# Casting the first pass of feed-forward weights on VectorE and ScalarE, keeping 14 blocks in SBUF, and moving five waits

## What was changed

- The first 72 blocks are loaded as fp32 by SyncE's queue, 1 MB halves into a staging buffer of four; VectorE casts one half of a block, ScalarE the other, into a window of 4. From block 72 on the window is a ring of 6, two of whose places lie in the old staging buffer.
- The gate's chunks are dealt out as 105 over the first step and 23 over the next 41 blocks. After them, 14 `d2` blocks are loaded once, in the second step, into `wbig` and other tiles that have come free, and stay for the steps after.
- The load of the query projection's weight waits until the kept blocks in `wbig` have been used in the last step.
- Moved waits: GpSimd ends a phase by a small memset and not by a drain; the 16 last pieces get room of their own and are loaded together; the store of the last gate tile goes back into the loop; in the projection phase VectorE does `rope` ahead of `finish` and `empty_x`; the bias of the exponential is a constant.

```diff
-NW = (7, 4)
+NW = (4, 4)
+RING = (6, 4)
 GATE_FROM = 12
+GATE_LAST = 112
+KEPT = range(18, 32)
 def cast_block(f, L):
-    return f == 0 and (L < FIRST or L >= NBLK - 8)
+    return f == 0 and L >= NBLK - 8
...
         elif L < FIRST:
-            upto = L - GATE_FROM + 1
+            upto = -(-105 * (L - GATE_FROM + 1) // (FIRST - GATE_FROM))
         else:
-            upto = 60 + -(-(total - 60) * (L - FIRST + 1) // 160)
+            upto = 105 + -(-(total - 105) * (L - FIRST + 1) // (GATE_LAST - FIRST + 1))
...
+                stg = sc2.enter_context(nc.sbuf_tensor("stg", [128, 4, 2048], F32))
+            stgb = sb1("stgb", [128, 4, 2, 2048], BF16)
...
+        def wait_unit(e, L, a):
+            u = 2 * L + a
+            e.wait_ge(d_unit[u % 4], 16 * (u // 4 + 1))
+            if L >= NW[0]:
+                e.wait_ge(p_win, L - NW[0] + 1)
+            if L - NW[0] >= 8:
+                wait_stored(e, L - NW[0])
...
+                def load_units(L):
+                    for a in range(2):
+                        u = 2 * L + a
+                        if L >= 2:
+                            e.wait_ge((v_cast, a_cast)[a], L - 1)
+                        e.dma_start(stg[:, u % 4, :], block_fp32(L)[:, a, :]).then_inc(d_unit[u % 4], 16)
+                def store(L):
+                    e.wait_ge(v_cast, L + 1)
+                    e.wait_ge(a_cast, L + 1)
+                    e.dma_start(block_bf16(L), home(f, L)).then_inc(d_dst[L % NW[0]], 16)
...
+                        if f == 0 and step[1] + 4 < FIRST:
+                            load_units(step[1] + 4)
+                        if f == 0 and 8 <= step[1] + 2 < FIRST:
+                            store(step[1] + 2)
+                        for L in LOADS_AT[f][step[1]]:
+                            load(L)
...
+            def cast(L):   # ScalarE
+                wait_unit(e, L, 1)
+                e.activation(home(0, L)[:, 1, :], stg[:, (2 * L + 1) % 4, :], AF.Identity).then_inc(a_cast, 1)
...
+                def cast(L):   # VectorE
+                    wait_unit(e, L, 0)
+                    e.tensor_copy(home(0, L)[:, 0, :], stg[:, (2 * L) % 4, :]).then_inc(v_cast, 1)
+                    if f == 0 and kind == "block" and key + 2 < FIRST:
+                        cast(key + 2)
...
-                        if q == NT * 4 - 1:
-                            e.wait_ge(p_g, NT * 4)
-                            e.dma_start(wbig[:, :, :], qkv_[:, :, :]).then_inc(d_wb, 16)
+                e.wait_ge(p_win, 8 + 64 * (KSTEPS - 1) + 32 + KEPT[7] + 1)
+                e.dma_start(wbig[:, :, :], qkv_[:, :, :]).then_inc(d_wb, 16)
...
+        def end_phase_pool(e, k):
+            e.memset(lnt[:, 0:1], 0.0).then_inc(phase, 1)
+            e.wait_ge(phase, 5 * k)
...
-                for q in range(8):
+                for q in range(16):
                     load_piece(q)
                 for q in range(16):
                     store_piece(q)
-                    if q + 8 < 16:
-                        load_piece(q + 8)
...
                 for n in range(NT + 1):
+                    if n:
+                        e.wait_ge(g_rms, n)
+                        rope(n - 1, 0)
+                        rope(n - 1, 1)
                     if n + 2 < NT:
                         finish(n + 2)
                     if n + 1 < NT:
                         empty_x(n + 1)
-                    if n:
-                        e.wait_ge(g_rms, n)
-                        rope(n - 1, 0)
-                        rope(n - 1, 1)
```

More of the change, by code:

```diff
@@ L46 @@
 FIRST = 72
-NW = (7, 4)
+NW = (4, 4)
+RING = (6, 4)
 GATE_FROM = 12
+GATE_LAST = 112
+KEPT = range(18, 32)
+PART = len(KEPT) // 2
 def block(L):
@@ L61, in cast_block, with kept @@
 def cast_block(f, L):
-    return f == 0 and (L < FIRST or L >= NBLK - 8)
+    return f == 0 and L >= NBLK - 8
+def kept(f, L):
+    stage, ks, i = block(L)
+    return KEPT.index(i) if f == 0 and stage == "d2" and ks and i in KEPT else None
 def chain_steps():
@@ L110, in window_loads, with load_plan @@
 def window_loads():
-    out, counts = {}, {}
+    out, before = {}, {}
+    counts = {}
     for f in range(2):
+        last, r = {}, 0
         for L in range(NBLK):
-            key = L % NW[f], cast_block(f, L)
-            counts[key] = counts.get(key, 0) + 16
-            out[f, L] = L % NW[f], key[1], counts[key]
-    return out
-WIN = window_loads()
+            if kept(f, L) is not None:
+                continue
+            if L < FIRST:
+                slot = L % NW[f]
+            else:
+                slot = r % RING[f]
+                r += 1
+            before[f, L] = last.get(slot)
+            last[slot] = L
+            if f == 0 and L < FIRST:
+                continue
+            key = slot, cast_block(f, L)
+            counts[key] = counts.get(key, 0) + 16
+            out[f, L] = slot, key[1], counts[key]
+    return out, before
+WIN, SLOT_BEFORE = window_loads()
+def load_plan(f):
+    at = {L: [] for L in range(-1, NBLK)}
+    todo = [L for L in range(FIRST if f == 0 else 0, NBLK)
+            if kept(f, L) is None or block(L)[1] == 1]
+    for L in range(-1, NBLK):
+        while todo:
+            before = SLOT_BEFORE.get((f, todo[0]))
+            if kept(f, todo[0]) is not None:
+                ready = L > GATE_LAST
+            else:
+                ready = (f == 1 or L >= FIRST - 2) if before is None else before <= L
+            if not ready:
+                break
+            at[L].append(todo.pop(0))
+    return at
+LOADS_AT = [load_plan(f) for f in range(2)]
 def thought_uses():
@@ L297, in build_nc @@
         pw = sb("pw", [128, 2])
-        ebias = sb("ebias", [128, 1])
         sA = sb("sA", [128, NT, 2])
@@ L338, in build_nc @@
             gbrow = sb1("gbrow", [1, D], BF16)
-            xt = sb1("xt", [128, 2, D])
+            with ExitStack() as sc2:
+                stg = sc2.enter_context(nc.sbuf_tensor("stg", [128, 4, 2048], F32))
+            stgb = sb1("stgb", [128, 4, 2, 2048], BF16)
+            with ExitStack() as sc2:
+                xt = sc2.enter_context(nc.sbuf_tensor("xt", [128, 2, D], F32))
+            xtb = sb1("xtb", [128, 2, 2, 2048], BF16)
             xn = sb1("xn", [128, D], BF16)
@@ L382, in build_nc @@
             encT = sb3("encT", [128, 2, NH, 512], BF16)
-            kr = sb3("kr", [128, 2, T], BF16)
-            vr = sb3("vr", [128, 2, TT, HD], BF16)
+            with ExitStack() as sc2:
+                kr = sc2.enter_context(nc.sbuf_tensor("kr", [128, 2, T], BF16))
+                vr = sc2.enter_context(nc.sbuf_tensor("vr", [128, 2, TT, HD], BF16))
+            xb = sb3("xb", [128, 8, 512])
             qr = sb3("qr", [128, 2, 4, 4, 128], BF16)
@@ L418, in build_nc @@
         v_bsel = sem("v_bsel")
-        d_win = [sem(f"d_win{i}") for i in range(max(NW))]
-        d_winh = [sem(f"d_winh{i}") for i in range(max(NW))]
+        d_win = [sem(f"d_win{i}") for i in range(RING[0])]
+        d_winh = [sem(f"d_winh{i}") for i in range(RING[0])]
+        d_unit = [sem(f"d_unit{i}") for i in range(4)]
+        d_kept = [sem(f"d_kept{i}") for i in range(2)]
+        v_cast = sem("v_cast")
+        a_cast = sem("a_cast")
         d_dst = [sem(f"d_dst{i}") for i in range(NW[0])]
@@ L477, in build_nc @@
         d_xo = [sem(f"d_xo{i}") for i in range(2)]
-        d_tr = [sem(f"d_tr{i}") for i in range(8)]
-        d_to = [sem(f"d_to{i}") for i in range(8)]
+        d_tr = [sem(f"d_tr{i}") for i in range(4)]
+        d_to = sem("d_to")
         p_s = sem("p_s")
@@ L514, in wait_slot @@
         def wait_slot(e, f, L):
-            before = L - NW[f]
+            before = SLOT_BEFORE[f, L]
+            if before is None:
+                return
             e.wait_ge(p_win, f * NBLK + before + 1)
@@ L520, in wait_slot, with home @@
                 wait_stored(e, before)
+        def home(f, L):
+            i = kept(f, L)
+            if i is None:
+                slot = WIN[f, L][0] if (f, L) in WIN else L % NW[f]
+                return spaces[f]["win"][:, slot, :, :] if slot < NW[f] else stgb[:, slot - NW[f], :, :]
+            if i < 8:
+                return wbig[:, 2 * i:2 * i + 2, :]
+            if i == 8:
+                return sg[:, :, :]
+            if i == 9:
+                return xfm[:, :, :, :].rearrange("p n k t -> p n (k t)")
+            return xtb[:, i - 10, :, :] if i < 12 else stgb[:, i - 10, :, :]
+        def wait_unit(e, L, a):
[5 more added lines that the diff above has]
+                wait_stored(e, L - NW[0])
         def wait_stored(e, L):
@@ L541, in piece @@
         def piece(q):
-            return xa[:, (q % 8) // 4, (q % 4) * 512:(q % 4) * 512 + 512]
+            return xa[:, q // 4, (q % 4) * 512:(q % 4) * 512 + 512] if q < 8 else xb[:, q - 8, :]
         def end_phase(e, k):
             e.drain().then_inc(phase, 1)
+            e.wait_ge(phase, 5 * k)
+        def end_phase_pool(e, k):
+            e.memset(lnt[:, 0:1], 0.0).then_inc(phase, 1)
```

(90 more changed lines are left out.)

## What the kernel has to compute

```python
x = x + 0.5 * ffn(layernorm(x))      # the weights are the same in both ffn
x = x + attention(layernorm(x))      # 16 query heads, 4 key/value heads, RMS norm, RoPE
x = x + 0.5 * ffn(layernorm(x))

def ffn(x):                          # x: [sequences, 2048, 2048], fp32
    x_norm = layer_norm(x, in_gamma, in_beta)
    thought = x_norm[:, -1, :] @ agg_w + agg_b          # one row per sequence
    for _ in range(4):
        t = layer_norm(thought, pn_gamma, pn_beta)
        t = gelu(t @ d1_w + d1_b)                       # 2048 -> 8192
        thought = thought + (t @ d2_w + d2_b)           # 8192 -> 2048
    broadcast = (thought @ bc_w + bc_b)[:, None, :]
    gate = sigmoid(x @ gate_w + gate_b)                 # every row
    return layer_norm(x + gate * broadcast, out_gamma, out_beta)
```

## Where the time went without the edit

| | before |
|---|---|
| time, median of 3 runs | 5176.2 us (5118.81 to 5200.16) |
| the profiled execution, its time | 5119.66 us |
| its span, slowest of 8 cores | 5118.6 us (5071.0 to 5118.6) |
| TensorE matmul, busy | 3857.7 us (75%) |
| VectorE, busy | 2745.6 us (54%) |
| ScalarE, busy | 2212.7 us (43%) |
| GpSimd, busy | 447.1 us (9%) |
| moved by DMA | 1042.74 MB, mean 204 GB/s |
| landing of a converted `d1` block | 63.7 us |
| landing of a `d1` block from its bf16 copy | 10.9 us |

### One profiled run, no edit

One profiled execution on the slowest core, in us unless ns is written; L12 is line 12 of the kernel. 1 busy time (PEld: TensorE's weight loads), 2 busy tenths in 40 slices (PEclk: granted clock), 3 DMA queues, 4 the chain that ended last, 5 costly groups with the idle time before them and its releaser, 6 DMA issues.

```text
span 5118.6 us, 67920 instructions; the slowest of 8 cores (5071.0 to 5118.6 us)
## 1 busy us (share of the span) xinstructions
PE 3857.7 (75%) x20616; PEld 1585.6 (31%) x20616; DVE 2745.6 (54%) x3386; ACT 2212.7 (43%) x3206; POOL 447.1 (9%) x950
## 2 busy tenths in 40 slices
PE   0465656777721789888868998988898989599887
PEld 0122222222300344444423433333333333243333
DVE  1101111111102777777578887776776767268777
ACT  0101101111100344444489988777787777023332
POOL 2000000000001111111000000000000000023232
PEclk9977777898855899999999999999999999799998
DMA  9999998999998355545171237877878777812222
GB/s 165 225 228 231 232 224 252 336 337 334 335 276 189 110 149 157 151 148 158 65 178 54 76 134 257 296 271 254 290 274 296 265 267 256 197 66 104 110 109 89
DMA packets 210940, 1042.74 MB, mean 204 GB/s; under 512 B 17944, under 2 KB 63056, under 8 KB 116896
## 3 DMA queue, kind: packets, MB, share of 16 engines
q1 hardware_dynamic: 157728, 864.25, 47.7%
q0 software_dynamic: 48256, 140.58, 18.3%
q10 hardware_dynamic: 4608, 33.56, 1.9%
HBM read 969.18 MB, written 226.49 MB: 234 GB/s over the span
## 4 chain that ended last, share of the span: by engine, by line
PE 31%; DMA 22%; DVE 16%; another core or an unknown queue 14%; issue 6%; ACT 6%; POOL 2%; SPq 1%; POOLq 1%; DVEq 0%; ACTq 0%
DMA win<-d2bf 9%; PE pS L1714 7%; PE pO L1728 6%; PE pM L1746 6%; PE pg L1614 5%; DMA win<-d1bf 5%; DMA xs<-xa 4%; DVE bst L1262 4%; PE pA L1586 3%; ACT pP L1107 3%; DMA d2bf<-win 2%; PE pj L1684 2%; DVE uu L1339 1%; DVE x2t L1351 1%
## 5 line engine op out<-in xcount | busy, mean ns | idle before, releaser
L1107 ACT ACTIVATE pP<-pS,ebias 128x512 bf16<-128x512 f32 x2048 | 1272.9, 690 | 309.5 <-PE pS L1714 283.7
L1427 DVE TENSOR_TENSOR acc<-acc,pP 128x1024 f32<-128x1024 f32 x768 | 939.6, 1223 | 310.8 <-ACT pP L1107 273.8
L1714 PE MATMUL pS<-qr,kr 128*128 128x512 bf16 x2048 | 667.8, 389 | 140.2 <-ACT pP L1107 110.1
L1728 PE MATMUL pO<-pP,vr 128*128 128x512 bf16 x2048 | 623.0, 386 | 0.1
L1746 PE MATMUL pM<-wbig,encT 128*128 128x512 bf16 x2048 | 604.2, 387 | 24.7 <-DVE encT L1441 12.4
L1614 PE MATMUL pg<-wbig,xfm 128*128 128x512 bf16 x2048 | 584.5, 450 | 0.9 <-DVE xfm L1282 0.9
L1003 ACT ACTIVATE sg<-pg 128x512 bf16<-128x512 f32 x128 | 76.4, 598 | 1022.3 <-PE pg L1616 999.1
L1614 PE MATMUL pg<-wbig,xf 128*128 128x512 bf16 x2048 | 485.1, 392 | 2.3 <-DVE xf L1486 2.3
L1586 PE MATMUL pA<-win,t2fm 128*32 128x512 bf16 x2048 | 185.0, 445 | 378.2 <-DMA win<-d2bf 238.8
L1586 PE MATMUL pA<-win,tfm 128*32 128x512 bf16 x2304 | 199.5, 433 | 342.1 <-DMA win<-d1w 188.1
L1684 PE MATMUL pj<-wbig,xf 128*128 128x512 bf16 x2048 | 454.2, 380 | 0.0
(11 more groups left out here) (161 smaller groups left out, 3664.9 us busy)
## 6 DMA issues: line engine op xcount, KB each, us to landing
win<-d1bf SPq DMA_DIRECT2D x224, 1024.0 KB, 10.9
win<-d2bf SPq DMA_DIRECT2D x224, 1024.0 KB, 12.6
xt<-x ACTq DMA_DIRECT2D x32, 1024.0 KB, 13.0
win<-d1w POOLq DMA_DIRECT2D x32, 1024.0 KB, 63.7
d1bf<-win SPq DMA_DIRECT2D x32, 1024.0 KB, 12.6
win<-d2w POOLq DMA_DIRECT2D x32, 1024.0 KB, 62.5
d2bf<-win SPq DMA_DIRECT2D x32, 1024.0 KB, 12.6
x2t<-x SPq DMA_DIRECT2D x32, 1024.0 KB, 6.5
```

What stands on the lines that cost most here:

```text
L1107: e.activation(pP[:, J % 4, i * 512:(i + 1) * 512], pS[kt % 3][:, :], AF.Exp, bias=ebias[:, 0:1], scale=1.0).then_inc(a_ex, 1)
L1427: e.tensor_tensor(acc[:, :], acc[:, :], pP[:, J % 4, :], ALU.add).then_inc(v_acc, 1)
L1714: e.matmul(pS[kt % 3][:, :], kr[:, sl, i * 128:(i + 1) * 128], qr[:, sl, :, h, :], start=True, stop=True).then_inc(p_s, 1)
L1728: q = e.matmul(pO[u % 2][:, :], vr[:, sl, kt, :], pP[:, J % 4, i * 512:(i + 1) * 512], start=(kt == 0), stop=(kt == TT - 1))
```

## Timing with the edit

Change in run time: -3.9%.

The change makes the kernel faster: 4942.47 us, median of 4 runs (4939.51 to 5177.72), against 5151.41 us (5118.81 to 5200.16; a fourth run, 5126.62 us, has joined the three of the table above). The ratio to the kernel before is 0.9613, 95% interval 0.9519 to 0.9706.

A forecast was written before the change was run, and what follows sets the result against it. Transfers were taken to bound the first stage, so bytes and their rate price it. The terms -60 - 88 + 20 + 20 - 40 = -148 us, on 5120 to 5176, gave 4995 us, range 4910 to 5080.

The forecast's parts named there:

- The kept blocks: First stage: keeping 14 blocks removes 28 reads of 1.05 MB at 335 GB/s, 88 us less.
- The casts: First step: 72 blocks as fp32 on the plain queue, 5.9 to 6.3 us each against 7.0 converted; 60 us less.
- The 20 us charged to the small staging buffer: First stage: the buffer holds only two blocks and hangs on VectorE's and ScalarE's order; 20 us more.
- 4 us of dry queues per block: First step: if casting and staging can't overlap, 72 x 4 = 288 us, about 5260 us; chance of slower 0.05.
- The late projection weight: After the last kept blocks: 8.4 MB load takes 56 us, mostly hidden by the next stage's first normalisations; 20 us charged.
- The end of attention: Late attention: loading all pieces ahead and dropping GpSimd's 24.32 us drain saves some 40 us of store chain and drain.
- The order of the rotation: Projection phase: the reordered rope was counted as nothing, 0 us.
- 40 us of charges: In the sum: 20 us for the late projection weight load and 20 us for the two-block staging buffer.
- some 2 us for either: First step: each half cast takes some 2 us of VectorE or ScalarE, which are idle there.

## Looking back

### Why the prediction was right, and where its sum was not

The prediction, 4995 us within 4910 to 5080, holds: 4942.47 us were measured. The main cause of the gain is that 14 weight blocks stay in SBUF: the first stage is bound by transfers, and the kept blocks take 28 reads, 29.36 MB, out of it. With the kept blocks alone taken back, the same part of the stage was 88 us longer (768.3 against 680.5 us). Close behind come the moved waits, 72 us by the ratio with them alone (0.9859), most of it in two places: the exponential's constant bias and VectorE's order in the projections.

- **The kept blocks, predicted -88 us: right.** 28 x 1.05 MB at 335 GB/s; measured 88 us, or 82 between two kernels on one chip. The DMA share stayed full in the passes that became shorter, so the bytes were the right price.
- **The casts, predicted -60 us for 72 blocks: wrong, nothing.** With the casts on VectorE and ScalarE, no kept blocks, and the gate and the projection weight as before, the kernel took 5060.12 us (one execution); without the casts and with the same moved waits it took 5059.60 to 5073.44 us. The step that failed took 7.0 us per converted block and some 6.1 us per fp32 block from two rates measured in different company. Both read the same fp32 bytes, and a full DMA share says that the time is taken, not by what: beside the converting queue the plain one ran at 387 GB/s, alone at 329, so what one gained the other lost (why it ran faster there no run shows). In the first step's `d2` blocks 110.4 and 113.6 MB crossed the HBM side in 349 us each.
- **The 20 us charged to the small staging buffer: not there.** The DMA share is 0.98 to 0.99 through the first step of the full change from 300 us on (0.89 from 200 to 300 us, some 10 us), and with the casts alone the first step ended at 824 us, against 819 without them. By the same run the danger that was named, 4 us of dry queues per block, did not come.
- **The late projection weight, predicted +20 us: too small as a wait, and of the wrong sign in the sum.** The charge took it that the next stage's first normalisations hide most of 56 us of loading. They hid little: the hand-over to the projections, 48 us with the moved waits alone, took 88 us, and TensorE waited 44.42 us for the key and value weights queued behind the late load. That is some 40 us; against the 66 us of the kernel before it looks like 22, because VectorE's new order, which empties the first turned tile sooner, had shortened the hand-over by 18 us. But the load also left a pass in which transfers set the time, and this gain was left out: together with the gate's new dealing it took 50 us off the first stage. In all the two were worth some 18 us (5042.20 us with both and no kept blocks, against 5060.12 us with neither). How they share it, and what the 43.4 us cost in which TensorE waits for the gate's weight at the start, was not tried apart.
- **The end of attention, predicted -40 us: wrong, some 6 us.** The trace's chain named the stores (that stretch became 10 us shorter, the next 4 us longer) and a drain of 24.32 us. With the drain put back alone the stretch from the last output product to the next phase's first gate product took 57.4 us, without it 56.3: behind the drain stood the output vectors, whose loads follow the last quarter of the gate weight on the same queue, and whose wait (36.13 us to landing) now ends last.
- **The order of the rotation, "counted as nothing": wrong, -27 us.** With the old order alone put back, the projections took 855.5 us, not 828.2, and TensorE waited 82.2 us for the rotated rows. That wait could have been read from the trace of before (80.6 us of TensorE's idle time in the projections), though only a third of it was to be gained: with the new order TensorE waits 59.6 us for the emptied tiles instead.
- **The exponential's bias, not counted: -28 us.** With the bias read from a tile again alone, each exponential took 687 ns and not 594, and attention 27 to 29 us more than in two other runs on that chip.

Put one upon the other, the measured steps are -72 us (the moved waits alone), 0 (the casts), -18 (the gate's dealing and the late weight) and -82 to -88 (the kept blocks): -172 to -178 us, near the 179 us between the medians of the cores. That the prediction's -148 us came close is in part luck. The -60 us for the casts and most of the -40 us at the end didn't come; against them stood 40 us of charges that the sum did not need and the gains from the order and the bias that it left out.

### What to carry to other kernels

In a stretch bound by transfers, price a change by the bytes that leave the stretch, at the HBM side: here what left counted in full. What only changes its queue may count for nothing, and the rate of one queue's packets, read where another queue shares the engines, is not its price alone. A wait at the head of the chain is worth no more than its distance to the next wait behind it, so look for what is queued behind the transfer or the drain that is to go. Small edits that come along with a large one (an operand, an order) are to be priced by their own rows: count times nanoseconds, and who waits for that engine.

### What the runs showed of the hardware that was not expected

- An exponential of 128x512 from PSUM takes 594 ns with a constant bias and 687 ns with a bias from a [128, 1] tile, over 2048 of each.
- The plain queue's packets took less time per byte beside the converting queue (387 GB/s) than with the engines to themselves (329 GB/s), though not on the same transfers: mostly stores in the first case, mostly loads in the second.
- A cast of 128x2048 from fp32 to bf16 takes 1236 ns on VectorE and 1908 ns on ScalarE, from the page of the kernel after; the prediction had some 2 us for either.
